# The passage from attention to the experts of a one-core layer: two blocks cut in sub-blocks, and other orders on each engine

## The edit

On TensorE, hidden piece 3 of block 0 is issued ahead of attention's last projection. Blocks 2 and 3 become sub-blocks 0 to 3 of two groups (experts 0, 1, 0, 1), of which the first two need only groups 4 and 5. On ScalarE the first two gelus of block 0 stand ahead of the last copy of y, a gelu on one column stands after the last exponential, and the splits of expert 1's second weights stand between the outputs of block 0. On VectorE the low part of block 0's rows comes straight after the last causal mask, three steps of norm and routing move, and the casts of hidden pieces 5 to 7 of block 0 go to GpSimd. GpSimd adds block 0's outputs ahead of the last group's scatters. The semaphore counts follow. The helpers of the old sub-blocks take the block number as a further argument; this part of the diff is left out.

```diff
+CAST_FIRST = (5, 6, 7)
...
+    def turn(n):
+        return n + 2 if not (isinstance(n, int) and n < 3) else n
+    def sub_turn(b, q):
+        return turn(b) + q
...
# SyncE
+        def load_half_rows(n, h, done):
+            cols = slice(SUB_G * h, SUB_G * (h + 1))
+            sp.dma_start(rows[n % 2][:, cols, :], of(slot_rows, n - 2)[:, BLK_G + SUB_G * h:BLK_G + SUB_G * (h + 1), :]
+                         ).then_inc(done, 16)
+        for half in range(SPG):
+            sp.wait_ge(sc_done[half], 16 * TOPK * TPS * (HALF_G + SUB_G))
+        for n in (2, 3):
+            sp.wait_ge(in_ps, KD * (n - 1))
+            sp.wait_ge(to_done, 2 * (n - 1))
+            load_half_rows(n, 0, first_rows_ld[n % 2])
         keep_x1(LAST, 1)
+        load_w1(2)
+        load_w2(2)
         for half in range(SPG):
             sp.wait_ge(sc_done[half], 16 * TOPK * TPS * G)
-        load_rows(2, 2, 0)
-        with sp.Fori(0, E // 2 - 1) as pair:
+        for n in (2, 3):
+            load_half_rows(n, 1, rows_ld[n % 2])
+        load_rows(4, 0, 2)
+        load_w1(3)
+        load_rows(5, 1, 3)
+        load_w2(3)
+        load_rows(6, 2, 2)
...
# GpSimd
+        for f in CAST_FIRST:
+            pool.wait_ge(gelu_done, f + 3)
+            pool.tensor_copy(hid_hi[:, f, :], hid[f % 2][:, :]).then_inc(pool_cast, 1)
         pool.wait_ge(resid, TILES)
         pool.wait_ge(w1_ld, 32)
         for i in range(PIECES):
             split_piece(w1_raw, w1_hi[1], w1_lo[1], i, w1_done)
-        for half in range(SPG):
-            scatter(G - 1, half, range(TOPK * TPS))
...
+        for p in range(SPG):
+            pool.wait_ge(x1_cp[p], 16 * (G - 1))
+        for g in range(HALF_G):
+            add(0, g, g, g)
+        scatter(G - 1, 0, range(0, 4))
+        for g in range(HALF_G):
+            see(g, 1)
+        scatter(G - 1, 0, range(4, 8))
+        scatter(G - 1, 1, range(TOPK * TPS))
+        add_rows(1, 1, 1)
         for p in range(SPG):
             pool.wait_ge(x1_cp[p], 16 * G)
-        def add_rows(n, k, e):
-            groups = range(BLK_G * (k // 2), BLK_G * (k // 2 + 1))
-            for j, g in enumerate(groups):
-                pool.wait_ge(y_done, BLK_G * n + j + 3)
-                pool.sem_inc(pool_past, 1)
-                pool.indirect_dma_start(sums, bass.IndirectOffsetOnAxis(ap=to[k % 2][:, j:j + 1], axis=0),
-                                        y[k % 2][:, j, :], None, compute_op=ALU.add).then_inc(added[g], 16)
-            for g in groups:
-                pool.wait_ge(added[g], 16 * (e + 1))
-                pool.sem_inc(added_seen, 1)
-        add_rows(0, 0, 0)
-        with pool.Fori(0, E // 2 - 1) as pair:
+        for q in range(SUBS):
+            for j in range(SUB_G):
+                add_sub(2, q, j)
+            for j in range(SUB_G):
+                see(sub_group(q, j), q % 2 + 1)
+        add_rows(4, 0, 2)
+        with pool.Fori(1, E // 2 - 1) as pair:
...
# ScalarE, the last tile of attention, and what follows it
                         rows_hi(0)
+                        gelu(0, 0)
+                        gelu(0, 1)
                     y_copy(n)
...
-        for f in range(FT):
+        for f in range(2, FT):
             gelu(0, f)
         route_exp(G - 1)
+        act.activation(gelu_warm[:, :], norm1_shift[:, 0:1], ACT.Gelu_apprx_tanh)
         rows_hi(1)
         for j in range(BLK_G):
             weighted(0, 0, j)
-        for j in range(PIECES):
             split_hi(w2_ld, w2_raw, w2_hi[1], 1, j, w2_hi_done)
...
+        for f in range(FT):
+            gelu(1, f)
+        rows_hi_sub(2, 0)
+        for j in range(BLK_G):
+            weighted(1, 1, j)
+        for q in range(SUBS):
+            for f in range(FT):
+                gelu_sub(2, q, f)
+                if q == 3 and f % 2 == 1:
+                    split_hi(w2_ld, w2_raw, w2_hi[0], 2, f // 2, w2_hi_done)
+            if q < 3:
+                rows_hi_sub(2, q + 1)
+            else:
+                rows_hi(4)
+            for j in range(SUB_G):
+                weighted_sub(2, q, j)
+                for i in range(2 * j, 2 * j + 2):
+                    if q == 2:
+                        split_hi(w1_ld, w1_raw, w1_hi[0], 2, i, w1_hi_done)
+                    if q == 3:
+                        split_hi(w1_ld, w1_raw, w1_hi[1], 3, i, w1_hi_done)
+        expert_block(4, 0, 2)
...
# TensorE
         hidden(0, 0, 0, 2)
+        hidden(0, 0, 0, 3)
         pe.wait_ge(resid, TILES - 1)
         project(TILES - 1)
-        for f in range(3, FT):
+        for f in range(4, FT):
...
+        def in_subs(b):
+            for q in range(SUBS):
+                for f in range(FT):
+                    hidden_sub(b, q, f)
+                if q < SUBS - 1:
+                    turn_sub(b, q + 1)
+                elif b == 2:
+                    turn_rows(4, 0, 3)
+                for j in range(SUB_G):
+                    outputs_sub(b, q, j)
+        for f in range(FT):
+            hidden(1, 1, 1, f)
+        turn_sub(2, 0)
+        for j in range(BLK_G):
+            outputs(1, 1, 1, j)
+        in_subs(2)
+        expert_block(4, 0, 2, 3)
...
# VectorE
                     if left > 1:
                         causal(n + 1, (t + 1) % TPS)
+                    if end and p == 1 and t == 3:
+                        rows_lo(0)
...
-                    if t == 1 and done:
+                    if t == (3 if end and p == 1 else 1) and done:
                         inverse_root(dve, ln, norm[old])
                         scale_logits(old, ln)
...
-                    if t == 3 and p == 1:
-                        if end:
-                            rows_lo(0)
+                    if t == 3 and p == 1 and not end:
                         write_x1(g, 0)
...
+        def low_first(f):
+            dve.wait_ge(pool_cast, CAST_FIRST.index(f) + 1)
+            dve.tensor_tensor(hid_lo[:, f, :], hid[f % 2][:, :], f32(hid_hi[:, f, :]), ALU.subtract).then_inc(hid_done, 1)
+        slot_tokens(0, 0, 0, 1)
+        split_hidden(0, 0)
         y_lo(TILES - 1)
-        slot_tokens(0, 0, 0, 1)
-        dve.sem_inc(hid_done, 2)
-        split_hidden(0, 0)
         split_hidden(0, 1)
         split_hidden(0, 2)
         residual(LAST, 1, 3, ln)
+        split_hidden(0, 3)
+        split_hidden(0, 4)
         variance(dve, ln, norm[1])
-        split_hidden(0, 3)
+        low_first(5)
         inverse_root(dve, ln, norm[1])
-        split_hidden(0, 4)
+        low_first(6)
         scale_logits(1, ln)
         shift_logits(rt, ln)
-        for f in range(5, FT):
-            split_hidden(0, f)
+        low_first(7)
+        write_x1(G - 1, 0)
+        rows_lo(1)
+        slot_tokens(1, 1, 1, 1)
         choose_first(G - 1, rt)
         choose_second(G - 1, rt)
         find_slots(G - 1, rt)
         write_x1(G - 1, 1)
-        rows_lo(1)
-        slot_tokens(1, 1, 1, 1)
         split_weights(0, 0)
...
+        def half_tokens(n, h, seen):
+            cols = slice(SUB_G * h, SUB_G * (h + 1))
+            done = (first_to_done, to_done)[h]
+            if h == 0:
+                dve.wait_ge(first_rows_ld[n % 2], 16)
+            else:
+                dve.wait_ge(rows_ld[n % 2], 32)
+            dve.wait_ge(added_seen, seen)
+            dve.tensor_copy(to[n % 2][:, cols], rows[n % 2][:, cols, TOKEN]).then_inc(done, 1)
+            dve.tensor_copy(weight[n % 2][:, cols], rows[n % 2][:, cols, PROBS + n - 2]).then_inc(done, 1)
+        for f in range(FT):
+            split_hidden(1, f)
+        rows_lo_sub(2, 0)
+        for q in range(SUBS):
+            for f in range(FT):
+                split_sub(q, f)
+            if q < SUBS - 1:
+                rows_lo_sub(2, q + 1)
+            half_tokens(2 + q % 2, q // 2, BLK_G * (q % 2 + 1))
+            for i in range(PIECES):
+                if q == 2:
+                    split_lo(w1_raw, w1_hi[0], w1_lo[0], i, w1_hi_done, i + 1, w1_done)
+            if q == 3:
+                rows_lo(4)
+                for i in range(PIECES):
+                    split_lo(w2_raw, w2_hi[0], w2_lo[0], i, w2_hi_done, PIECES + i + 1, w2_done)
+                for i in range(PIECES):
+                    split_lo(w1_raw, w1_hi[1], w1_lo[1], i, w1_hi_done, PIECES + i + 1, w1_done)
+                slot_tokens(4, 0, 2, 3)
+        expert_block(4, 0, 2, 3, 3)
+        with dve.Fori(1, E // 2 - 1) as pair:
```

More of the change, by code:

```diff
@@ L265, in layer @@
     pool_hi = m.sem("pool_hi")
+    first_rows_ld = [m.sem(f"first_rows_ld{i}") for i in range(2)]
+    first_to_done, pool_cast = m.sem("first_to_done"), m.sem("pool_cast")
     in_ps, in_hi, in_lo, to_done = (m.sem(n) for n in ("in_ps", "in_hi", "in_lo", "to_done"))
@@ L321, in groups @@
         body(G - 1)
-    SUBS, SUB_G, SUB_N = 4, 2, BLOCKS - 2
+    SUBS, SUB_G, SUB_N = 4, 2, (2, BLOCKS - 2)
     def sub_cols(q):
@@ L420, in _ @@
         groups(sp, of_group)
+        def load_half_rows(n, h, done):
[8 more added lines that the diff above has]
```

(173 more changed lines are left out.)

27 lines of the change are left out of this document (14 added, 13 removed).

## What the kernel has to compute

```python
# X: (16, 512, 256) and d = 16, H = 16; F = 1024
Q, K, V = X @ Wq, X @ Wk, X @ Wv                        # reshaped to heads
W = cumsum(einsum('blhd,blhe->blhde', K, V), axis=1)
Y = einsum('blhd,blhde->blhe', Q, W) @ Wo
x = layernorm(X + Y)
xg = x.reshape(groups, tokens, 256)
probs = softmax(xg @ w_router);  _, idx = top_k(probs, 2)
# place of a token in its expert's list: cumulative count over choices and tokens; over 128: dropped
dispatch = one_hot(priority, 128);  combine = probs[..., None] * dispatch
expert_in = einsum('gth,gtec->gech', xg, dispatch)
h = gelu(einsum('gech,ehf->gecf', expert_in, wi))
out = einsum('gech,gtec->gth', einsum('gecf,efh->gech', h, wo), combine)
x = layernorm(x + out)
```

## The kernel as it stood

| | us |
|---|---|
| time, median of 3 runs (847.95 to 850.41) | 848.09 |
| the profiled execution's own time | 848.83 |
| its span | 847.0 |
| TensorE busy (94%) | 794.0 |
| VectorE busy (69%) | 582.4 |
| ScalarE busy (46%) | 386.5 |
| GpSimd busy (44%) | 370.2 |
| TensorE busy in 500 to 520 us / 520 to 540 us | 20.00 / 20.00 |
| TensorE busy in 455 to 460 us | 3.18 of 5 |
| TensorE's granted clock in 445 to 450 us | 0.75 |
| TensorE's granted clock in 460 to 465 us | 0.66 |

### Profiler output for the unedited kernel

The page is one execution under the profiler, slowest core; times in us unless marked ns, Lnnn a source line. Parts: engine busy times, 40 slices in busy tenths (PEclk is TensorE's granted clock), DMA queues, the critical chain, the costliest instruction groups (busy, mean ns, idle before and its releaser), DMA issues. The chain is left out here.

```text
span 847.0 us, 23144 instructions
## 1 busy us (share of the span) xinstructions
PE 794.0 (94%) x9092; PEld 705.5 (83%) x9092; DVE 582.4 (69%) x1424; ACT 386.5 (46%) x909; POOL 370.2 (44%) x398
## 2 busy tenths in 40 slices
PE   8999999999999999999779999999999999999960
PEld 7888888888888888888668879889998999899950
DVE  4578878888797888978686256654565456654875
ACT  4544545454464554555133234543454344433561
POOL 3553283654718355382754643232333223225540
PEclk9999999999999999999998999999999999999985
DMA  9922231232322123223401553542435323427489
GB/s 317 348 91 77 77 123 33 81 101 91 114 77 94 60 83 101 91 90 108 143 9 55 160 99 95 152 100 51 100 68 141 72 33 94 121 26 201 110 248 312
DMA packets 86336, 96.26 MB, mean 114 GB/s; under 512 B 7038, under 2 KB 82084, under 8 KB 86256
## 3 DMA queue, kind: packets, MB, share of 16 engines
q1 hardware_dynamic: 70624, 77.48, 28.1%
q0 software_dynamic: 15360, 17.35, 11.2%
q10 hardware_dynamic: 272, 0.26, 0.1%
HBM read 51.91 MB, written 52.04 MB: 123 GB/s over the span
## 5 line engine op out<-in xcount | busy, mean ns | idle before, releaser
L584 POOL DMA_INDIRECT sums<-y,to x52 | 92.6, 1781 | 181.7 <-ACT y L775 173.4
L1233 DVE TENSOR_TENSOR s_sb<-bS,cmask 128x1024 f32<-128x1024 f32 x128 | 150.3, 1215 | 5.7 <-PE bS L950 4.9
L512 POOL DMA_INDIRECT slots<-x1g,idx_g x128 | 126.4, 988 | 54.0 <-issue 36.4
L885 PE MATMUL bS<-inT_hi,w_lo 128*128 128x512 f32 (+1 forms) x288 | 109.2, 379 | 9.9 <-ACT hid L767 7.3
L767 ACT ACTIVATE hid<-bS 128x512 f32<-128x512 f32 x112 | 66.7, 599 | 92.7 <-PE bS L887 80.7
L886 PE MATMUL bS<-inT_lo,w_hi 128*128 128x512 f32 (+1 forms) x288 | 107.5, 373 | 0.0
L887 PE MATMUL bS<-inT_hi,w_hi 128*128 128x512 f32 (+1 forms) x288 | 107.3, 372 | 0.0
L1396 DVE TENSOR_TENSOR w_lo<-w_raw,w_hi 128x512 fp32r<-128x512 f32 x52 | 34.6, 690 | 70.0 <-ACT w_hi L757 70.0
L1416 DVE TENSOR_TENSOR hid_lo<-hid,hid_hi 128x512 fp32r<-128x512 f32 x112 | 77.9, 695 | 3.9
L885 PE MATMUL bY<-w_hi,hid_lo 128*128 128x256 f32 x256 | 73.9, 289 | 2.7 <-DVE hid_lo L1416 2.7
L950 PE MATMUL bS<-q_exp,kT 32*128 32x256 f32 x1024 | 73.3, 400 | 1.5 <-ACT kT L669 1.2
(11 more groups left out here) (182 smaller groups left out, 2113.9 us busy)
## 6 DMA issues: line engine op xcount, KB each, us to landing
slots<-rows SPq DMA_DIRECT2D x16, 544.0 KB, 8.8
rows<-slots SPq DMA_DIRECT2D x16, 544.0 KB, 5.6
x_sb<-in_L_attn_X SPq DMA_DIRECT2D x16, 512.0 KB, 3.9
w_raw<-in_L_ffn_wi SPq DMA_DIRECT2D x8, 1024.0 KB, 7.5
w_raw<-in_L_ffn_wo SPq DMA_DIRECT2D x8, 1024.0 KB, 6.0
sums<-x1g SPq DMA_DIRECT2D x16, 512.0 KB, 2.9
xin<-in_L_attn_X SPq DMA_DIRECT2D x15, 512.0 KB, 4.5
x<-sums SPq DMA_DIRECT2D x5, 1024.0 KB, 6.3
```

The source lines that it names most:

```text
L512: pool.indirect_dma_start(slots, bass.IndirectOffsetOnAxis(ap=idx_g[:, j:j + 1], axis=0), x1g[:, half * TPS + t, :], None, bounds_check=la ...
L584: pool.indirect_dma_start(sums, bass.IndirectOffsetOnAxis(ap=to[k % 2][:, j:j + 1], axis=0), y[k % 2][:, j, :], None, compute_op=ALU.add). ...
L885: pe.matmul(o, w_lo, y_hi, start=first, stop=False)
L1233: dve.tensor_tensor(s_sb[r % 2][:, 2 * half:2 * half + 2, :, :, :].rearrange("p i h j q -> p (i h j) q"), bS[half][:, :, :].rearrange("p i ...
```

## Measured

Run time went down by 1.1%.

The changed kernel took 840.39 us (median of 4 runs, 838.14 to 841.14) against 848.99 us (median of 4, 847.95 to 850.41) for the kernel before on the same chip: a ratio of 0.9891, with an interval of 0.9872 to 0.9909. It is faster by about 1.1%, inside the range and some 5 us short of the forecast time.

The account below looks back on a forecast made before the run. TensorE was taken to set the pace, with gaps while other engines feed it and a lowered clock after most. Waits 11 plus clock 5, less 2 for VectorE's chain and 1 for sub-blocks, gave 13 us: 835 us, range 829 to 842.

Parts of the forecast that it names:

- What the waits give back, 11 us: TensorE's waits, 400 to 500 us: yT_lo 2.2 us, inT_lo 1, gelus 6 of 6.8, block 2's rows 1.7 would go.
- The clock, 5 us back of about 8: TensorE between 400 and 500 us: lowered granted clock after gaps costs about 8 us, of which 5 us come back.
- Block 0's outputs and the placing would wait for VectorE's chain, 2 us put back: VectorE still carries block 0's splits, both x1 writes and routing in one chain, delaying outputs and placing: 2 us lost.
- Half as wide matmuls and more hand-overs, 1 us: In blocks 2 and 3, half as wide matmuls and more hand-overs would cost about 1 us.
- Nearly all of it on the path to the end: Nearly all of the 13 us would shorten the kernel, because TensorE runs without gaps after 500 us.
- The way to a slower kernel, late scatters and late adds that stop the sub-blocks: Block 0's adds delay scatters; sub-blocks 1 to 3 each wait some 5 us, clock falls: about 853 us; slower: chance 0.03.

## Looking back

### Why the prediction was right, and what it missed

13 us were forecast and 8.6 measured. The main cause of the 8.6 us is that TensorE no longer stops and slows down in the transition: its idle time and the time lost to a lower clock between 400 and 500 us fell from 23.4 to 12.0 us, and this stretch of the program (from the sixth group's placing to block 5's rows) became 10.7 us shorter. The new orders on ScalarE, VectorE and TensorE by themselves measured 0.9900 and 0.9928 of the kernel before (8.5 and 6.1 us), the sub-blocks with GpSimd's order by themselves 0.9941 (5.0 us), and both together 0.9891 and 0.9887 (9.3 and 9.6 us). About 1 us of each of these figures has another source: the nine blocks behind block 5's rows became 1.05 us shorter in every changed kernel (see the last section).

**What the waits give back, 11 us: held.** The forecast took away the wait for yT_lo, 1 us of inT_lo, 6 us of gelu waits and the wait for block 2's rows. The trace shows 2.2, 1.5, 6.4 and 1.7 us, together 11.8; the 6.4 are 6.8 us for gelus less the 0.4 that a sub-block waits for one.

**The clock, 5 us back of about 8: held.** The loss fell from 7.6 to 2.7 us, so 4.9 came back. The granted clock fell in stretches behind gaps in both traces: after the change to 0.66 behind waits of 2.7 and 1.8 us, and to 0.69 behind one of 3.8 us. It did not fall behind each of them: in the trace before it stayed at 1.00 up to 425 us behind the wait of 2.2 us that ended at 418 us.

**Block 0's outputs and the placing would wait for VectorE's chain, 2 us put back: right in kind, too small.** This is the term that was mis-sized. The wait for low parts grew by 1.7 us and the placing's is new with 3.8, 5.5 us in all. (In a second trace of the same kernel the placing waited 2.5 us, which makes 4.2.) The order is one reason: with the choice of experts moved ahead of the x1 writes, of block 1's low parts and of its tokens, the 3.8 us vanished and the kernel took 835.67 us (0.9834 of the kernel before, where the change as it stands has 0.9891). The other reason was not in the sum at all: four x1 writes that take 1.38 us by themselves took 3.68 us while GpSimd split weights, and with those splits left out the same chain of VectorE's instructions took 6.5 us and not 11.6. What that is worth in the kernel's time is not shown: the run kept ScalarE busy instead, and the placing then waited 6.0 us. The splits themselves hardly moved (431.0 to 439.7 us, behind the three casts, where they ran from 429.4 to 437.7 us before); it is the writes that moved beside them, from 418.3 to 436.5 us. Nor does the run with the earlier choice of experts part the two reasons, as it also moved the writes behind the splits, where they took 1.38 us. By the Trainium skill, page "SBUF — State Buffer", section "Who interferes with whom", VectorE's copies, casts and tensor_scalar can run in a mode with two ports, and then one of VectorE and GpSimd blocks the other for a whole instruction instead of slowing it; a tensor_tensor with both inputs in SBUF contends with GpSimd's reads, and a reduction never contends. The trace agrees in kind: the x1 writes (tensor_scalar) and logits (tensor_tensor, 1.26 us against 0.18 without the splits) are held up, while the reduction between them keeps its 0.22 us. The three casts themselves gained less than they could: GpSimd was still issuing scatters until 427.9 us, and VectorE idled 1.41 us for the first of them.

**Half as wide matmuls and more hand-overs, 1 us: held.** TensorE's busy time times the granted clock, added up from the sixth group's placing to block 5's rows, is what it would need there at full clock without gaps: 121.6 us before and 122.0 after. With the sub-blocks alone it is 122.6, with the new orders alone 120.9 and 120.5. So the sub-blocks cost 1.0 to 1.2 us of TensorE's work. The new orders took 0.7 to 1.1 us of it away, which the forecast had not counted and no run here explains.

**Nearly all of it on the path to the end: not quite.** 10.7 us were gained in the transition and 8.4 arrived. One part is the start of the program: the sixth group's placing came 1.1 us later in the changed kernel's trace. TensorE did not wait longer there. Its granted clock fell, to 0.84, 0.50 and 0.80 in the three stretches of 2 us from 12 to 18 us, where it was 1.00 in the trace before, and at 26 us it is 1.2 us behind. The clock fell like this in three of the eight traces, whose placing came at 401.9 to 402.4 us, and not in the other five, where it came at 400.5 to 401.1. The kernel with the new orders alone was traced twice and had it once (400.5 and 401.9 us), so this can differ between executions of one kernel, and nothing here ties it to the change. The other part is in the last blocks, which took 59.6 us before, 61.9 to 62.3 in every kernel with the sub-blocks, and 60.3 with the new orders alone. TensorE's waits there are 0.4 us before and 1.8 after, and its busy time is 59.2 and 59.9 us at full clock in both. The longest of the waits (1.0 us) is for a gelu that stood behind VectorE, which waited 3.6 us, where it waited 2.7 before, for an add of block 13 to be seen. Why that add is seen later, and why TensorE is busy 0.8 us longer, was not tried and stays open. The nine blocks between gave 1.05 us that the forecast had not counted.

**The way to a slower kernel, late scatters and late adds that stop the sub-blocks: did not happen.** The last scatter was issued at 478.9 us, 4.7 us later than before. Yet the only wait of a sub-block is 0.45 us at 514 us, for a gelu. Where the blocks were left whole and only the orders changed, the rows did become the limit: the wait for them was 4.3 us. This is what the sub-blocks buy, and side by side on one chip the kernel with them had 0.9887 of the time before and the one without them 0.9928.

So the sum should have read 11.8 + 4.9 for the waits and the clock, less 5.5 for VectorE and about 0.5 for the rest (1.0 for the sub-blocks, less what the new orders took off TensorE's work): 10.7 us in the transition. Of that 3.4 us were lost at both ends and 1.05 us came back in the nine blocks between, which gives the 8.4 us between the two spans.

### What to carry to other kernels

Where several engines feed the one that sets the pace, take its waits one by one, as each is a term that can be read. Then add up the chain of the engine that becomes the next limit, in its new order and with the durations that its instructions have beside their new neighbours. Within that chain, put what TensorE waits for ahead of what only must be done some time. When a stage is moved forward, look at the transfer it reads: blocks that came 6.9 us sooner waited 4.3 us for rows until they were cut so that the first half needs only what is already there.

### What was not expected of the hardware

A VectorE instruction of four columns took 1.12 us beside GpSimd's splits, with 0.16 us as its usual time. It was held up for 0.96 us, and one of 32 columns for 1.08 us (1.26 against 0.18). So a chain of tiny steps loses by this as well as a wide one.

ScalarE's table loads moved out of the loop. The changed kernel has the ones below (line, engine, operation, times; busy us, mean ns; idle us before it), none of them behind 437.6 us.

```profile
L736 ACT ACT_TABLE_LOAD x1 | 1.3, 1283 | 1.4 <-PEq L1699 1.4
L808 ACT ACT_TABLE_LOAD x1 | 1.3, 1283 | 0.0
L732 ACT ACT_TABLE_LOAD x1 | 1.3, 1283 | 0.0
L850 ACT ACT_TABLE_LOAD x1 | 1.3, 1283 | 0.0
```

The kernel before had one in each pass of the loop over experts, at 457.9, 559.3 and 653.3 us, though the loop uses nothing but the gelu and plain copies. Between the exponential and this loop stand only copies, and in every changed kernel a gelu comes between. That this is why is inferred from the places of the loads. The nine blocks up to block 14 took 211.12 us with the loads and 210.04 to 210.07 in all seven traces without them. For the first gelus behind the last two loads TensorE waited 0.25 us each, which is half of the 1.05 us; the other half is time in which it was busy. By the Trainium skill, page "ScalarE: Activation LUTs", section "What ACT_TABLE_LOAD costs", a load is about 1283 ns and a drain comes on top; the trace agrees with the first, and no row here shows the second by itself.
